# Four graph layers on eight cores: another place for each head's sum, the last head in halves, and small gated products in the seams

## What was changed

Each head's eight summing steps are placed in the next head's unit (`STEPS`: two, three and three at tiles 2, 4 and 6), where before they were spread over the next two units. `post` and `mix` of the head before that move one place earlier, and ScalarE's and VectorE's order in a unit follows. In the first head a turn stands between the two scores of a pair. The last head's sum is made in two halves of four tiles; its two mixing halves add to the bank of head 6, and each half's result is added to `hout`, spread and copied apart, so that the first output scores need only half of `hd`. The last pieces of the output sum are reordered. Products whose results nobody reads are added: five at the end of layer 0, ten around the norm and the projection ahead of the first head, and, in layers 2 and 3 each, two of three longer ones stay and two groups of four short ones are added, gated on the first tile's leaned and masked values.

```diff
@@ -360,6 +360,7 @@
...
                 last.then_inc(S["res_t"], 1)
+            keep_busy(ps_d[:, 0:P], 5)
...
@@ -815,8 +816,10 @@
...
+    last_cat = [y[0][q] for q in range(2)]
...
+    STEPS = ((), (0, 1), (2, 3, 4), (5, 6, 7))
...
@@ -867,6 +870,8 @@
                 slot_free(pe, u, i)
...
+                    if u == HEADS and i == 0:
+                        pe.wait_ge(hout_done, LAST + p)
                     last = nc.tensor.matmul(slot(u, i)[:, halves[q]], rows[part, i * P:(i + 1) * P],
                                             columns[q][part, :], start=True, stop=True)
                 last.then_inc(at.scored, 1)
...
@@ -896,11 +901,21 @@
                 if h == 0:
                     pe.wait_ge(weights.rest_in, 48)
                 pe.wait_ge(cat_done, 2 * h + 2)
-                if h == LAST:
+                for q, rows in enumerate(rows_of):
+                    last = nc.tensor.matmul(at.ps_post[rows, :], wo[:, h, :], cat[q][:], start=True, stop=h < LAST - 1)
+                last.then_inc(mixed, 1)
+
+            def mix_last(q):
+                pe.wait_ge(cat_done, 2 * LAST + q + 1)
+                nc.tensor.matmul(at.ps_post[rows_of[q], :], wo[:, LAST, :], last_cat[q][:], start=False, stop=True)\
+                    .then_inc(mixed, 1)
+
+            def spread_out(q):
+                if q == 0:
+                    pe.wait_ge(spread, 2)
                     pe.wait_ge(hout_done, LAST)
-                for q, rows in enumerate(rows_of):
-                    last = nc.tensor.matmul(at.ps_post[rows, :], wo[:, h, :], cat[q][:], start=True, stop=True)
-                last.then_inc(mixed, 1)
+                nc.tensor.matmul(banks[q], twice[rows_of[q]].rearrange("p c f -> p (c f)"), hout[rows_of[q], :],
+                                 start=True, stop=True).then_inc(out_spread, 1)
 
             def turn(h, i):
                 if i >= 0:
@@ -912,75 +927,89 @@
                 for q in range(2):
                     pe.wait_ge(y_ready[q], h // 2 + 1)
                 for i in range(0, NT, 2):
-                    for k in range(2):
-                        score(h, i + k, xt, y[h // 2 % 2])
-                    turn(h, i - LAG)
+                    apart = h == 0 or (h == 1 and i == 0)
+                    score(h, i, xt, y[h // 2 % 2])
+                    if apart:
+                        turn(h, i - LAG)
+                    score(h, i + 1, xt, y[h // 2 % 2])
+                    if not apart:
+                        turn(h, i - LAG)
                     if i == 0 and h >= 2:
-                        head_sum(h - 2, (5, 6, 7))
-                    if i == 2 and h >= 2:
                         post(h - 2)
                     if i + 1 == PROJECT_AT and h % 2 == 1 and h < LAST:
                         pe.wait_ge(at.masked, 8 * h + i + 1)
                         project((h + 1) // 2, [at.ps_score[place[(h + 1) // 2, "pair"] % 2][:, c] for c in halves])
-                    if i == 4 and h >= 2:
+                    if i == 2 and h >= 2:
                         mix(h - 2)
-                    if i == 4 and h >= 1:
-                        head_sum(h - 1, (0, 1))
-                    if i == 6 and h >= 1:
-                        head_sum(h - 1, (2, 3, 4) if h < LAST else (2, 3, 4, 5, 6, 7))
+                    if i >= 2 and h >= 1:
+                        head_sum(h - 1, STEPS[i // 2])
                     turn(h, i + 1 - LAG)
 
             pe.wait_ge(weights.g_ready, 1)
             for q in range(2):
                 nc.tensor.matmul(banks[q], ident[:], ww[:, 0:4, :].rearrange("p h d -> p (h d)"), start=True, stop=True)
+            def keep_busy(times):
+                for _ in range(times):
+                    nc.tensor.matmul(at.ps_turn[0][:, 0:P], ident[:], ident[:], start=True, stop=True)
+
+            pe.wait_ge(norm.squared, 2)
+            keep_busy(3)
+            pe.wait_ge(norm.rooted, len(norm.parts) if norm.first else 1)
+            keep_busy(2)
             for q in range(2):
                 pe.wait_ge(norm.normed, q + 1)
                 for m in range(TPH * q, TPH * (q + 1)):
                     last = nc.tensor.transpose(at.ps_score[0][:, m * P:(m + 1) * P],
                                                twin[:, m].rearrange("p c f -> p (c f)"), ident[:])
                 last.then_inc(xt_turned, 1)
+            keep_busy(3)
             pe.wait_ge(xt_ready, 2)
             project(0, banks)
+            keep_busy(2)
             for h in range(HEADS):
                 unit(h)
 
+            pe.wait_ge(at.masked, 8 * LAST + 7)
+            for step in (0, 1):
+                at.pe_late_sum(pe, LAST, 0, 4, step, late_banks[0], hx_rows)
             at.pe_turn(pe, LAST, 5, ident)
-            post(LAST - 1)
-            pe.wait_ge(at.masked, 8 * LAST + 7)
-            for step in range(4):
+            for step in (2, 3):
                 at.pe_late_sum(pe, LAST, 0, 4, step, late_banks[0], hx_rows)
             at.pe_turn(pe, LAST, 6, ident)
-            mix(LAST - 1)
+            post(LAST - 1)
             at.pe_turn(pe, LAST, 7, ident)
-            for step in range(4):
-                at.pe_late_sum(pe, LAST, 4, 2, step, piece_of(late_banks[1], 4, 2), hx_rows)
             pe.wait_ge(at.masked, 8 * LAST + 8)
             post_last(0)
-            for step in range(4):
-                at.pe_late_sum(pe, LAST, 6, 2, step, piece_of(at.ps_turn[0], 6, 2), hx_rows)
+            for step in (0, 1):
+                at.pe_late_sum(pe, LAST, 4, 4, step, late_banks[1], hx_rows)
+            mix(LAST - 1)
+            for step in (2, 3):
+                at.pe_late_sum(pe, LAST, 4, 4, step, late_banks[1], hx_rows)
+            mix_last(0)
             post_last(1)
-            mix(LAST)
-            pe.wait_ge(spread, 2)
-            pe.wait_ge(hout_done, HEADS)
-            for q, rows in enumerate(rows_of):
-                nc.tensor.matmul(banks[q], twice[rows].rearrange("p c f -> p (c f)"), hout[rows, :], start=True,
-                                 stop=True).then_inc(out_spread, 1)
-            for k in range(TPH):
-                last = nc.tensor.transpose(at.ps_turn[0][:, k * P:(k + 1) * P], hout[:, k * P:(k + 1) * P], ident[:])
-            last.then_inc(om_turned, 1)
+            spread_out(0)
+            mix_last(1)
 
             def fold_out(n, to):
                 first, count = PIECES[n]
-                pe.wait_ge(at.late_copied, 3 + n + 1)
+                pe.wait_ge(at.late_copied, 2 + n + 1)
                 for i in range(count):
                     c = first % TPH + i
                     last = nc.tensor.matmul(to[:, i * F:(i + 1) * F], at.late[first // TPH][:, c * P:(c + 1) * P],
                                             fold[:], start=True, stop=True)
                 last.then_inc(folded, 1)
 
-            pe.wait_ge(hd_ready, 2)
+            pe.wait_ge(hd_ready[0], 1)
             for i in range(NT):
+                if i == TPH:
+                    pe.wait_ge(hd_ready[1], 1)
                 score(HEADS, i, hd, (hout, hout))
+                if i == 1:
+                    spread_out(1)
+                    for k in range(TPH):
+                        last = nc.tensor.transpose(at.ps_turn[0][:, k * P:(k + 1) * P], hout[:, k * P:(k + 1) * P],
+                                                   ident[:])
+                    last.then_inc(om_turned, 1)
                 if i == 2:
                     pe.wait_ge(om_ready, 1)
                 if i >= 2:
@@ -989,20 +1018,21 @@
                     for step in (2 * (i - 6), 2 * (i - 6) + 1):
                         at.pe_late_sum(pe, HEADS, 0, 4, step, banks[0], om_rows)
             at.pe_turn(pe, HEADS, 6, ident)
-            for step in range(4):
+            for step in (0, 1):
                 at.pe_late_sum(pe, HEADS, 4, 2, step, piece_of(banks[1], 4, 2), om_rows)
             at.pe_turn(pe, HEADS, 7, ident)
+            for step in (2, 3):
+                at.pe_late_sum(pe, HEADS, 4, 2, step, piece_of(banks[1], 4, 2), om_rows)
             pe.wait_ge(at.masked, 8 * HEADS + 8)
             fold_out(0, late_banks[0])
+            for step in range(4):
+                at.pe_late_sum(pe, HEADS, 6, 2, step, piece_of(at.ps_turn[0], 6, 2), om_rows)
             fold_out(1, last_banks[0])
-            pe.wait_ge(at.untied[1], 8 * (HEADS + 1))
             layer2.turn_weights(pe, spare)
             layer3.turn_weights(pe, other_spare)
-            for step in range(4):
-                at.pe_late_sum(pe, HEADS, 6, 2, step, piece_of(at.ps_turn[0], 6, 2), om_rows)
+            fold_out(2, last_banks[1])
             layer2.mix_weights(pe, spare)
             layer3.mix_weights(pe, other_spare)
-            fold_out(2, last_banks[1])
             layer2.tensor(pe)
             layer3.tensor(pe)
 
@@ -1028,21 +1058,35 @@
                 elif h >= 1:
                     at.dve_untie(dve, h - 1, NT + i)
 
+            def invert(h, i):
+                if i >= 0:
```

(107 more changed lines are left out.)

## The program it belongs to

```python
def gat_layer(x, graph, W, b):                 # layer 1, per batch
    h = x @ W
    s = jnp.einsum('bnd,bmd->bnm', h, h) * graph
    s = jnp.where(s == 0.0, -1e16, s)
    a = jax.nn.softmax(s, axis=2)
    return jnp.einsum('bnm,bmd->bnd', a, h) + b
...
heads = jax.vmap(lambda W, b: gat_layer(flow_x, graph, W, b))(Wh, bh)   # 8 heads of 128
cat = jnp.moveaxis(heads, 0, 2).reshape(B, N, H * D)
x = jax.nn.leaky_relu(cat, negative_slope=0.01)
out = gat_layer(x, graph, W_out, b_out)                                 # output attention, 64 features
return jax.nn.leaky_relu(out, negative_slope=0.01)
...
# layers 2 and 3: e = leaky(e_src_i + e_dst_j); softmax of e over the graph; attention @ h
...
h = maximum(layernorm(x), 0); x = x + layer0(h, ...)      # hypergraph layer
h = maximum(layernorm(x), 0); x = x + layer1(h, ...)      # the attention above
h = maximum(layernorm(x), 0); x = x + layer2(h, ...)
h = maximum(layernorm(x), 0); x = x + layer3(h, ...)
```

## Baseline

| what | before |
|---|---|
| median of three runs (lowest to highest) | 427.9 us (425.41 to 438.83) |
| profiled execution: its time | 429.63 us |
| profiled execution: span of its slowest core (of all cores) | 427.6 us (421.3 to 427.6) |
| TensorE busy, share of the span | 379.7 us, 89% |
| VectorE | 314.1 us, 73% |
| ScalarE | 303.3 us, 71% |
| GpSimd | 163.3 us, 38% |
| granted TensorE clock, mean of the core shown | 0.955 |

### Its profile

How to read it: one execution, slowest core, us unless ns; L and a number is a source line. 1 busy time by engine, 2 the same in 40 slices (tenths; PEclk the granted TensorE clock), 3 DMA queues, 4 the chain that set the end, 5 groups by cost and what they waited for, 6 DMA issues and landing times.

```text
span 427.6 us, 7897 instructions; the slowest of 8 cores (421.3 to 427.6 us)
## 1 busy us (share of the span) xinstructions
PE 379.7 (89%) x3078; PEld 196.2 (46%) x3078; DVE 314.1 (73%) x573; ACT 303.3 (71%) x475; POOL 163.3 (38%) x140
## 2 busy tenths in 40 slices
PE   7847999999996879999999999999987999689694
PEld 7734334333342344454445444544333465466353
DVE  4578999999766888686868686868216774784783
ACT  4668999999834678777777677768435756965882
POOL 3103799999910554444444444444200000000003
PEclk9968999999996899999999999999999999699888
DMA  5861000000000000000000000000000000000001
GB/s 118 254 155 21 1 2 0 0 2 0 1 2 1 0 2 2 2 2 0 2 2 2 2 2 0 2 2 2 2 0 2 0 2 2 0 2 2 1 2 25
DMA packets 9332, 6.56 MB, mean 15 GB/s; under 512 B 7120, under 2 KB 8272, under 8 KB 9296
## 3 DMA queue, kind: packets, MB, share of 16 engines
q1 hardware_dynamic: 9296, 6.07, 5.7%
HBM read 5.81 MB, written 0.26 MB: 14 GB/s over the span
## 4 chain that ended last, share of the span: by engine, by line
PE 52%; DVE 8%; ACT 6%; issue 3%; DVEq 0%; POOL 0%
PE bank L870 13%; PE bank L716 12%; PE bank L689 9%; PE bank L728 3%; PE bank L1504 3%; DVE l_prob L661 2%; ACT l_prob L1665 2%; ACT l_prob L1671 2%; PE bank L1489 2%; PE bank L902 2%; PE bank L887 1%; DVE l_pt L708 1%; PE bank L1463 1%; PE bank L935 1%; PE bank L863 1%
## 5 line engine op out<-in xcount | busy, mean ns | idle before, releaser
L679 POOL TENSOR_SCALAR l_prob<-l_prob,l_rowinv 128x1024 f32<-128x1024 f32 x64 | 71.7, 1120 | 92.1 <-DVE l_rowinv L675 90.3
L668 ACT ACTIVATE l_prob<-l_prob,l_negmax 128x1024 f32<-128x1024 f32 x72 | 82.7, 1151 | 30.5 <-DVE l_negmax L661 30.5
L661 DVE CUSTOM_DVE_ANT_0 l_prob<-bank,mask 128x1024 f32<-128x1024 f32 x72 | 87.6, 1217 | 13.4 <-PE bank L870 12.2
L163 POOL TENSOR_TENSOR l_r<-l_r,l_ex 128x1024 f32<-128x1024 f32 x32 | 75.8, 2395 | 20.1 <-ACT l_ex L541 20.0
L708 DVE COPY l_pt<-bank 128x512 f32<-128x512 f32 x72 | 49.5, 687 | 35.0 <-PE bank L689 34.8
L689 PEld LDWEIGHTS bank<-ident,l_prob 64*128 64x128 f32 x1152 | 44.4, 138 | 53.6 <-issue 34.1
L870 PE MATMUL bank<-y,xt 64*128 64x512 f32 x256 | 64.1, 619 | 1.6 <-DVE y L1015 1.0
L701 ACT ACTIVATE l_pt<-bank 128x512 f32<-128x512 f32 x72 | 42.5, 591 | 22.6 <-PE bank L689 22.4
L689 PE MATMUL bank<-ident,l_prob 64*128 64x64 f32 x1152 | 49.8, 225 | 6.9 <-DVE l_pt L708 5.2
L716 PE MATMUL bank<-l_pt,twin 128*64 128x512 f32 x224 | 52.2, 598 | 0.0
L535 ACT ACTIVATE l_r<-l_zc,l_nagg 128x1024 f32<-128x1024 f32 x32 | 36.6, 1145 | 5.1 <-DVE l_zc L377 5.0
(11 more groups left out here) (293 smaller groups left out, 555.2 us busy)
## 6 DMA issues: line engine op xcount, KB each, us to landing
pairs<-in_adj_dram SPq DMA_DIRECT2D x4, 1024.0 KB, 19.5
l_ww<-in_L_gnn_Wh_dram SPq DMA_DIRECT2D x2, 256.0 KB, 17.5
x<-in_x_dram SPq DMA_DIRECT2D x1, 256.0 KB, 2.9
l_r<-in_L_gnn_H_dram SPq DMA_DIRECT2D x1, 256.0 KB, 3.9
l_wo<-in_L_gnn_W_out_dram SPq DMA_DIRECT2D x1, 256.0 KB, 16.2
out_dram<-x SPq DMA_DIRECT2D x1, 192.0 KB, 2.4
l_w_in<-in_L_gnn_W_dram SPq DMA_DIRECT2D x2, 32.0 KB, 2.8
l_fcw<-in_L_gnn_fcW_dram SPq DMA_DIRECT2D x2, 32.0 KB, 6.3
```

Source lines behind the costliest of these rows:

```text
L163: nc.gpsimd.tensor_tensor(r[s % 4][:], r[s % 4][:], ex[s % 2][:], ALU.add).then_inc(S["t_done"], 1)
L661: self.nc.vector.tensor_tensor_reduce(out=self.prob[i % 4][:], in0=score, in1=mask, scale=-1.0, scalar=3.0e38, op0=ALU.add, op1=ALU.min, a ...
L668: self.nc.scalar.activation(self.prob[i % 4][:], self.prob[i % 4][:], ACT.Exp, bias=self.negmax[:, c], scale=-1.0, accum_out=self.rowsum[: ...
L679: self.nc.gpsimd.tensor_scalar(self.prob[i % 4][:], self.prob[i % 4][:], self.rowinv[:, i % 4:i % 4 + 1], 1.0, ALU.mult, ALU.mult).then_in ...
```

## Measured

Change in run time: -1.1%.

The changed kernel takes 422.27 us (median of four runs, 422.03 to 423.16) against 428.54 us (four runs, 425.41 to 438.83) beside it. Some runs of a kernel fall in a slower state, as that of 438.83 us did, and only the others are compared: the ratio is 0.989, 95% interval 0.9865 to 0.9915. In the 26 runs of the kernel before that came with the experiments its median is 426.99 us; against that the gain is 4.7 us, or 1.1%. The profiled execution took 422.21 us, and its slowest core has a span of 420.4 us (417.1 to 420.4 over the cores).

The account below looks back on a forecast made before the run. The prediction took TensorE as the bound in the middle of the attention. Its terms, 1.2 + 1.2 + 2.8 + 0.5 + 1.5 = 7.2 us off 427.9 us, gave 420.7 us, range 414 to 426 us.

Parts of the forecast that it names:

- The order inside the heads: First two heads of the attention: a head's sum placed inside the next head fills TensorE's idle time, about 1.2 us gained.
- The steady heads: Middle of the attention: TensorE busy 21.00 of 21.00 us, product counts kept, so little gain beyond the first two heads.
- another way to lose time in these heads: ScalarE's leaky passes before its second exponential make turns late, stalling TensorE some 1.5 us in each of six heads; about 431 us.
- The last seam: Last turns before the output attention to first output score, 20.1 us: 3.8 us less, about 1 us given back, net 2.8.
- ScalarE's two extra copies: Output attention: two more copies between ScalarE's first two output exponentials give back about 1 us.
- The clock before the first head: Seam before the attention: products that keep the clock up gain only the faster first two tiles, about 1.2 us.
- twice their later pace: Seam before the attention: at the low clock twelve score matmuls take 4.60 us, said to be twice their later pace.
- The tail: End of the output attention: the reordered tail gives about 0.5 us.
- Layers 2 and 3: New gated products may raise the clock, 0.81 in layer 2's stretch; limited by ScalarE, about 1.5 us for both layers.

## Afterwards

### Why the prediction was right, and where steps missed

The forecast was 7.2 us off in five terms, 420.7 us, most likely within 2%. The time is 422.27 us and the gain 4.7 us. So the gain was forecast 2.5 us too large, and four of the five terms were too large for what was measured. That the time misses by only 1.6 us is in part luck: the forecast counted from 427.9 us, the median of three runs, and the kernel before takes 426.99 us in 26.

**The main cause.** The gain stands at the end of the attention, and two things make it in about equal parts: the last three summing steps of each head moved one unit earlier, so that the second head's unit, where TensorE had idle time, holds three more and the last one three less; and the output attention starts on half of its operand `hd` behind a sum made in two halves. From head 8's first mask to the first mask of the output attention the time fell from 43.05 to 37.94 us. With the order inside the heads changed alone that stretch was 40.56 us, with the last head by halves and the output part alone 40.42 us; 2.49 and 2.63 us add up to the 5.11 us of both. About 1.5 us of this is given back: heads 2 to 7 take 1.8 us more, less head 1's 0.7, and the output tiles 0.46 us more. Between the first mask and layer 2 that leaves 3.6 us. The order alone, the last head alone and the added products alone took 0.9, 2.2 and 0.9 us off the whole time; their sum, 4.0 us, and the 4.7 of all together agree within the noise, as the interval of each reaches 0.7 to 1.0 us to either side.

**The order inside the heads: 1.2 us forecast for the first two, 1.4 measured for the whole order.** The forecast said that the number of products in the steady heads stays and so the moved sums can only fill TensorE's idle time early on. That held: at the opening of head 2 TensorE's idle time fell from 2.07 of 10.60 us to 0.54 of 11.60. Head 2 takes up three more summing steps, 2.73 us by the chain of the steady heads, for 1.05 us; head 8's unit is rid of them for 2.49 us. Head 1 gained 0.7 us with its new order of turns, scores, masks and exponentials, which no run took apart. That the sum comes near the forecast is in part luck, as it put the steady heads at nothing, and they lost 0.75 us together.

**The steady heads are not as free as said.** They lost 0.1 us each, and 0.24 in the two that also project the next pair. In those two, heads 4 and 6, TensorE's work at the opening pair of tiles is now shorter, without a sum, and VectorE sets the pace there: in head 4 the chain that ended last lies on VectorE from 194.65 to 199.75 us. VectorE's timeline in head 4 of the kernel after:

```profile
194.65 1.22 DVE L662 CUSTOM_DVE_ANT_0 l_prob<-bank,mask 128x1024 f32<-128x1024 f32 x1 [0.34 <-PE bank L875]
...
195.87 0.69 DVE L709 COPY l_pt<-bank 128x512 f32<-128x512 f32 x1
...
196.55 1.21 DVE L662 CUSTOM_DVE_ANT_0 l_prob<-bank,mask 128x1024 f32<-128x1024 f32 x1
...
197.76 0.67 DVE L709 COPY l_pt<-bank 128x512 f32<-128x512 f32 x1
198.52 1.23 DVE L662 CUSTOM_DVE_ANT_0 l_prob<-bank,mask 128x1024 f32<-128x1024 f32 x1
```

and two weight loads of TensorE in the same pair:

```profile
197.82 0.55 PEld L875 LDWEIGHTS bank<-y,xt 64*128 64x128 f32 x4 [0.31 <-DVE l_negmax L662]
...
199.81 0.21 PEld L866 LDWEIGHTS bank<-xt,l_g 64*64 64x64 f32 x8 [0.25 <-DVE l_negmax L662]
```

VectorE runs without a gap, and the score and the projection wait for its masks. In heads 3, 5 and 7 the chain stays on TensorE; the first two summing steps take 1.80 us there, where they took 1.72 before, which is most of their 0.1 us, and why is not shown. The forecast named another way to lose time in these heads, ScalarE's exponential of the second tile coming behind the leaky passes, at 1.5 us a head. The waits of heads 4 and 6 put their loss on VectorE, and it is far smaller. This reading comes from the trace alone; no run undid VectorE's order by itself.

**The last seam: 2.8 us net forecast, 2.2 measured.** The forecast took the spread and the copy of the second half off the path, reordered the sums, and let ScalarE's two extra copies give back 1 us. With all of this alone, the stretch from head 8's first mask to the first output mask lost 2.63 us and the eight output tiles took 0.46 us longer.

The path itself was sized nearly right. From the last turns of head 8 (the forecast calls them those of head 6) to the first output score it was 20.13 us and is 16.74 us with the last head changed alone: 3.4 us less, for 3.8. The step that missed lies behind that score. The forecast put nothing there, but the first score needs both halves of `hout`, and its second product now waits until VectorE has added the second half. The chain before, from the first score to the first mask,

```profile
323.69 1.15 PE bank L870 x4
...
325.00 0.77 DVE l_prob L661
```

and a weight load of the first score after:

```profile
316.93 0.30 PEld L875 LDWEIGHTS bank<-hout,hd 64*128 64x128 f32 x4 [0.56 <-DVE hout L1114]
```

From the first score's start to the first mask it was 1.31 us and is now 2.09 us, so 0.78 of the 3.4 us are lost again. Of the gain that is left, 1.95 us is the wait for the whole `hd` (the changed kernel with both halves spread and copied first took 39.89 instead of 37.94 us there), and by subtraction 0.7 us is the halves and the merged mixing.

The two copies push the second exponential back by what the forecast said: it starts 2.10 us behind the first, against 1.14 us with both copies ahead of the first. But the eight tiles lost only 0.46 us by it, for 1. The timeline of the kernel after shows the copies on ScalarE, and the third mask, which also waits for scores that now stand behind the second spread and the turns:

```profile
319.50 1.15 ACT L669 ACTIVATE l_prob<-l_prob,l_negmax 128x1024 f32<-128x1024 f32 x1 [3.72 <-DVE l_negmax L662]
...
320.65 0.57 ACT L1161 ACTIVATE om<-bank 128x512 f32<-128x512 f32 x1
...
321.12 0.58 ACT L1161 ACTIVATE hd<-bank 128x512 f32<-128x512 f32 x1
...
321.60 1.14 ACT L669 ACTIVATE l_prob<-l_prob,l_negmax 128x1024 f32<-128x1024 f32 x1
321.61 1.23 DVE L662 CUSTOM_DVE_ANT_0 l_prob<-bank,mask 128x1024 f32<-128x1024 f32 x1 [0.67 <-PE bank L875]
```

With both copies ahead of the first exponential, and the second spread and the turns ahead of the first score, the eight tiles took 14.55 us again; the copies and the products were not put back apart.

**The clock before the first head: 1.2 us forecast, 0.3 to 1.0 measured by core.** The added products did hold the clock: it was 0.73 to 0.82 from 124 to 143 us on the eight cores before and 1.00 on all of them after, and also with these products alone. On the slowest cores the two products on the head weights fell from 3.75 us, at a granted clock of 0.50, to 1.96 us at 1.00. The Trainium skill, "TensorE: Matmul & The Clock Gate", section "What's actually happening", states two levels of the array's clock, 1.2 GHz for an idle array and 2.4 GHz for a busy one; the clocks of these two rows and the ratio of 1.91 between them agree with it. But the norm, the mask conversions and the copies on VectorE and ScalarE set when the first scores can start, as the forecast said, and so the gain lies mostly in the first scores: on the slowest cores the first mask came 0.86 us sooner behind the norm, 0.67 of it between the first score and that mask. The median over the cores fell by 0.53 us. What the clock had cost differs by core: with the added products alone the time from the norm to head 2's first mask is 23.8 us on every core, and before it was 24.07 us on the four cores with a clock of 0.82 and 24.71 to 24.77 us on the four with 0.73 to 0.75. So the step that missed is the size: the forecast counted two tiles at "twice their later pace", but twelve records in 4.60 us against eight in 1.77 us are 1.7 times, of the second tile's gain little lasts, and half of the cores had lost only 0.27 us.

**The tail: 0.5 us forecast, 0.04 measured. This step missed.** It counted TensorE's order, and TensorE did start the third fold earlier (9.15 us behind the start of the last mask instead of 9.54). But VectorE sets this stretch. Its timeline after the change:

```profile
339.82 0.86 DVE L1131 SCALAR_TENSOR_TENSOR last_act<-bank,l_rowinv_out,l_bout 128x64 f32<-128x64 f32 x4 [1.33 <-PE bank L998]
...
346.52 0.68 DVE L1410 SCALAR_TENSOR_TENSOR hx<-hx,layer_ln_rstd 128x256 f32<-128x256 f32 x1
```

From the first fold on, VectorE has work almost without a gap, and the first fold came no earlier: its first product started 5.41 us behind the start of the last mask, against 5.26 before. The scaling that ends the norm starts 13.26 us behind that mask, against 13.30.

**Layers 2 and 3: 1.5 us forecast, 0.57 measured, and not shown to come from the added products.** The time from layer 2's first tile to the end was 69.37 us before and 68.80 after; with the last head's part alone, without any of these products, it was 68.81 us too. The step that failed is that the gated products raise the clock there by enough to matter. In the first 18 us of layer 2 the median over the cores is 0.81 with them and without. Single cores have 0.91 there, or in the first 18 us of layer 3, and such a layer takes about 0.8 us less: without the gated products 11 of 48 such stretches were at 0.91 (three kernels, eight cores, two layers), with them 24 of 48, most of them in layer 3. So they may bring some 0.4 us, an estimate from these counts ((24 - 11) / 48 x 2 layers x 0.8 us); three executions on either side do not show it, and it is far from 1.5 us.

### What to carry to other kernels

Where one engine is busy from end to end, moving its work between stages pays as far as the stage that receives it idles: here three steps of 2.73 us cost 1.05 us in the head that took them, and left 2.49 us less at the end. In a seam, ask of each product whether the next stage's first instruction needs all of it; here starting on half of one operand took 1.95 us off the path, the work that was pushed behind the start cost 0.46 us, and 0.78 us was lost because the first score still needed all of the other operand. Before crediting a reordered tail, look for the engine that has no gap in it: here that was VectorE, and with TensorE's earlier third fold the stretch became 0.04 us shorter.

### What was not expected of the hardware

Without the added products the granted clock ahead of the first head differs by core, and the time follows it. In the three kernels without them, cores with a mean clock of 0.91 from 124 to 143 us took 9.56 or 9.57 us from the norm to the first mask, cores with 0.82 took 9.84 us, and cores with 0.73 to 0.75 took 10.33 to 11.34 us; with the added products the clock is 1.00 and the time 9.56 or 9.57 us on every core. In layers 2 and 3 the clock differs by core with them too (0.83 to 0.91 from 345 to 365 us in the kernel after), and without them the two layers' time differs by about 1 us (68.50 to 69.48 us). Two cores of the kernel with all of `hd` ahead of the first output score, which has the added products, took 70.63 and 71.43 us there; why is not shown. The products added in these layers did not keep the clock at its full level.
